# Sixty-four small attention heads: one at a time, or in groups of four of one batch

## The chip, the cores and the metric

The kernel runs on one core of one Trainium2 chip. A core has TensorE (PE in the profile; its weight loads are PEld), VectorE (DVE), ScalarE (ACT), GpSimd (POOL) and SyncE (SP, which here only issues DMAs). Each engine works through its own queue of instructions in order, and engines wait for each other by semaphores. SBUF and PSUM are its memories of 128 partitions; PSUM has eight banks of 512 float32 per partition. The metric is the device time of one execution in microseconds (us), the median of several runs.

## The reference

A Macaron block: half a feed-forward stack (two layers of local attention and a gated MLP), a global causal attention, and the same half stack again, each on a layer norm. Only the global attention changes here: 4 batches, 1024 positions, 16 heads of 8 columns, so 64 pairs of batch and head.

```
x = x + 0.5 * ffn(layernorm(x)); x = x + attn(layernorm(x), Wq, Wk, Wv, Wo); x = x + 0.5 * ffn(layernorm(x))

def attn(x, Wq, Wk, Wv, Wo):                  # B, S, D = 4, 1024, 128;  H, hd = 16, 8
    q, k, v = ((x @ W.T).reshape(B, S, H, hd).transpose(0, 2, 1, 3) for W in (Wq, Wk, Wv))
    q, k = rope(q), rope(k)
    scores = einsum('bhqd,bhkd->bhqk', q, k) / sqrt(hd)
    attn = softmax(where(causal, scores, min), axis=-1)
    out = einsum('bhqk,bhkd->bhqd', attn, v).transpose(0, 2, 1, 3).reshape(B, S, D)
    return out @ Wo.T
```

## The kernel before

The program runs one stage after the other: layer norm, two feed-forward layers, layer norm, the projections of the global attention, its 64 heads (the head stage), the output projection, and again layer norm and two layers. The feed-forward layers aren't touched.

*Projections* (a loop over the four batches). TensorE makes q, k and v, VectorE and GpSimd turn q and k by their positions, and ScalarE and VectorE write each float32 value as three bfloat16 parts. `store_parts(b)` has SP store these parts to DRAM (`scratch`, twelve DMAs), and ScalarE may overwrite the parts of the next batch only when those DMAs have landed. `load_stacks(i, u)` loads a head's nine parts by nine parts back, as a stack of 72 rows for queries (`qst`) and one for keys (`kst`), so that one bfloat16 product of the stacks gives float32 scores; `stack_tail` fills rows 72 to 95. SP loads the first four heads between `store_parts(0)` and `store_parts(1)`.

*Head stage.* Each head is done in a first pass that finds the maximum of each row, and a second one that takes exponentials:
- First pass, twelve jobs (`max_job`, L769 and L772 on TensorE): a query tile of 128 rows against up to 512 keys, with the causal mask added on the diagonal by a product with the identity, into one bank of `psr`. VectorE takes the maximum of each (L1145). There are two banks in turn.
- Five small VectorE instructions split the 8 maxima of a partition into three bfloat16 parts (`split_maxima`, L1167 to L1181); TensorE turns them (L826), VectorE copies them (L1154, `nT`), and SP stores them as three further rows of the query stack (`store_max`, L504).
- Second pass, eight jobs (`exp_job`, L783 and L786): a key tile against all queries from it on, up to 1024 columns, into a pair of banks (`ps_qk` or `ps_s`, in turn). ScalarE takes the exponential of each (L1393) into `pT`.
- `products` (L800): the exponentials times the values (8 columns and one of ones). An output has 9 partitions, and TensorE can work on four column groups of 32 at once: here key tiles 0 to 3 (or 4 to 7) of one head stand in the four groups of `acc`. Three blocks of four such float32 products make a head. ScalarE copies `acc` (L1403), TensorE turns it back in eight transposes (L836), and VectorE adds up the four groups, inverts and multiplies (`finish`, L1188 to L1194).

TensorE's order in a head is a list (`ORDER`): jobs of head i in the first pass stand between jobs of head i-2 in the second. The loop body holds four heads and runs 15 times.

Of the kernel before, what the change touches and what calls it, by code (L numbers as in the profile page):

```python
# [8 lines left out]
BF16 = mybir.dt.bfloat16  # L9
# [4 lines left out]
P = 128  # L14
# [13 lines left out]
STACK = 96  # L28
# [4 lines left out]
TURN = 4  # L33
CHUNKS = [(i, c) for i in range(NT) for c in range(1 + i // 4)]
# [22 lines left out]
def program(nc, x, wqkv, qkscale, wo, w1, w2, cols, rope_cos, rope_sin, bandmask, identb_d, identf_d,  # L57
            gw, g_cos, g_sin, causal, stack_tail, out):
    ctx = ExitStack()
    with ctx:  # L60
# [3 lines left out]
        def sem(name):  # L64
# [60 lines left out]
                 for t in (qT[:].rearrange("p b j q -> p (b j q)"), oT[:].rearrange("p j b q -> p (j b q)"))]  # L125
        kst, qst = [t[:].rearrange("p a u k -> p (a u k)").bitcast(BF16).rearrange("p (u t) -> p u t", u=TURN)
                    for t in (pr, prT)]
# [3 lines left out]
        pT = [t1[:, 0, :], t1[:, 1, 0:896], t2[:, 0, 0:768], t2[:, 1, 0:640],  # L131
              qkn[:, 0, 0:512], qkn[:, 0, 512:896], qkn[:, 1, 0:256], qkn[:, 1, 256:384]]
        acc = psr[:, 2:4, :]
        acc_sb = sqk
        causal_s = sb("causal_s", [P, 2, P], BF16)
        vh = sb("vh", [P, 2, NT, VW])
        nm = sb("nm", [P, 2, 2, NT])
        nres = sb("nres", [P, 2, NT])
        nparts = sb("nparts", [P, 2, 3, NT], BF16)
        nT = sb("nT", [3 * NT, 2, P], BF16)  # L140
        osum = sb("osum", [P, 2, NT, VW])
        orec = sb("orec", [P, 2, NT])
# [69 lines left out]
        N_MEMSET = 12  # L212
# [13 lines left out]

        st_in = [sem(f"st_in{u}") for u in range(TURN)]
        tail_in = sem("tail_in")
        p1_ps = one("p1_ps", len(CHUNKS))
        p1_max = one("p1_max", len(CHUNKS))  # L230
        nm_done = one("nm_done", 1)
        n1_done = one("n1_done", 1)
        r1_done = one("r1_done", 1)
        n2_done = one("n2_done", 1)
        n3_done = one("n3_done", 1)
        nT_ps = one("nT_ps", 1)
        nT_sb = one("nT_sb", 1)
        nT_in = [sem(f"nT_in{u}") for u in range(TURN)]
        p2_ps = one("p2_ps", NT)
        p2_exp = one("p2_exp", NT)  # L240
        vh_done = one("vh_done", 1)
        pv_ps = one("pv_ps", 2)
        acc_done = one("acc_done", 1)
        fin_ps = one("fin_ps", 1)
        osum_done = one("osum_done", 1)
        orec_done = one("orec_done", 1)
        o_done = one("o_done", 1)
# [10 lines left out]
                       esum_done, rsum_done, y1_done, hc_done, hn_done, glu_done, yo_done, p1_max, nm_done, n1_done,  # L258
                       r1_done, n2_done, n3_done, nT_sb, vh_done, osum_done, orec_done, o_done],
            "scalar": [rn_log, rn_done, sq_done, qkt_sb, pt_sb, o2_sb, v_sb[0], v_sb[2], v_sb[3], exp_done, hq_done, lnv_done, rstd_done,  # L260
                       gelu_done, p2_exp, acc_done],
            "tensor": [qk_ps, v_ps, qkt_ps, pt_ps, o2_ps, s_ps, wo_ps, mean_ps, var_ps, g_ps, a_ps, w2_ps,
                       p1_ps, nT_ps, p2_ps, pv_ps, fin_ps],
# [41 lines left out]
        def head_steps(eng, step):  # L305
            for i in range(TURN):
                step(i, i)
            with eng.Fori(1, HEADS // TURN) as g:
                for u in range(TURN):
                    step(g * TURN + u, u)  # L310
            for u in range(3):
                step(HEADS + u, u)

        def live(i, back):

            return not isinstance(i, int) or back <= i < HEADS + back

        def ring1(i, u):

            jobs = [("max", i, c) for c in range(len(CHUNKS))] if live(i, 0) else []  # L320
            if live(i, 1):
                jobs.insert(8, ("nT", i - 1, 0))
            first = (u + 1) % 2 if not isinstance(i, int) or i else 0
            return [(*job, (first + n) % 2) for n, job in enumerate(jobs)]

        def ring1_free(eng, i, jobs, n):

            if n < 2:
                kind, head, c = "max", i - 1, len(CHUNKS) - 2 + n
                if isinstance(head, int) and head < 0:  # L330
                    return
            else:
                kind, head, c, _ = jobs[n - 2]
            need(eng, p1_max if kind == "max" else nT_sb, 0, head, c + 1)

        def ring2(i, u):

            jobs = [("exp", i - 2, kt) for kt in range(NT)] if live(i, 2) else []
            if live(i, 3):
                jobs.insert(4, ("fin", i - 3, 0))  # L340
            first = (u + 1) % 2 if not isinstance(i, int) or i > 2 else 0
            return [(*job, (first + n) % 2) for n, job in enumerate(jobs)]

        def ring2_free(eng, i, jobs, n):

            if n < 2:
                kind, head, c = "exp", i - 3, NT - 2 + n
                if isinstance(head, int) and head < 0:
                    return
            else:  # L350
                kind, head, c, _ = jobs[n - 2]
            need(eng, p2_exp if kind == "exp" else osum_done, 0, head, c + 1)

# [38 lines left out]

        def turn_at(i, u, per, first):

            if isinstance(i, int):
                return (i // TURN) * per + first
            return (i - u) * (per // TURN) + first


        @block.sync
        def _(sp):
# [72 lines left out]
            for u in range(TURN):  # L476
                sp.dma_start(kst[3 * 3 * GD:STACK, u, :], stack_tail[0]).then_inc(tail_in, 16)

# [11 lines left out]
            def load_stacks(i, u):  # L490

                if live(i, TURN):
                    need(sp, pv_ps, 0, i - TURN + 1, 0)
                src = scratch[0, bass.ds(i, 1), :, :, :].rearrange("o j d t -> (o j d) t").unsqueeze(0)
                sp.dma_start(qst[0:9 * GD, u, :], src.broadcast_to([3, 3 * GD, S])).then_inc(st_in[u], 16)
                sp.dma_start(qst[9 * GD:STACK, u, :], stack_tail[1]).then_inc(st_in[u], 16)
                for j in range(3):
                    sp.dma_start(kst[3 * GD * j:3 * GD * (j + 1), u, :],
                                 scratch[1, bass.ds(i, 1), j, :, :].broadcast_to([3, GD, S])).then_inc(st_in[u], 16)

            def store_max(i, u):

                need(sp, nT_sb, 0, i, 1)
                sp.dma_start(qst[9 * GD:9 * GD + 3, u, :], nT[:, u % 2, :]).then_inc(nT_in[u], 16)  # L504

            def head_step(i, u):
                if live(i, 0):
                    load_stacks(i, u)
                if live(i, 2):
                    store_max(i - 2, (u - 2) % TURN)  # L510


            store_parts(0)
            for u in range(2):
                sp.wait_ge(gparts_out[u], 96 * 2)
            for i in range(TURN):
                load_stacks(i, i)
# [4 lines left out]
            for i in range(TURN - 2):  # L522
                store_max(i, i)
            with sp.Fori(1, HEADS // TURN) as g:
                for u in range(TURN):
                    head_step(g * TURN + u, u)
            for i in range(HEADS, HEADS + 2):
                head_step(i, i % TURN)
# [15 lines left out]
        def _(pe):  # L544
# [215 lines left out]
            pe.wait_ge(tail_in, 16 * TURN)  # L760
# [3 lines left out]
            def max_job(i, u, c, bank):  # L764

                t, half = CHUNKS[c]
                lo, hi = half * 512, min((t + 1) * P, (half + 1) * 512)
                diag = hi == (t + 1) * P
                last = pe.matmul(psr[:, bank, 0:hi - lo], qst[0:STACK, u, t * P:(t + 1) * P], kst[0:STACK, u, lo:hi],  # L769
                                 start=True, stop=not diag)  # L770
                if diag:
                    last = pe.matmul(psr[:, bank, hi - lo - P:hi - lo], identb[:], causal_s[:, 0, :], start=False, stop=True)  # L772
                last.then_inc(p1_ps.sem, 1)

            def exp_job(i, u, kt, bank):

                if kt == 0:
                    pe.wait_ge(nT_in[u], turn_at(i, u, 16, 16))
                where = (ps_qk, ps_s)[bank]
                n = S - kt * P  # L780
                for lo in range(0, n, 512):
                    hi = min(n, lo + 512)
                    last = pe.matmul(where[:, lo // 512, 0:hi - lo], kst[0:STACK, u, kt * P:(kt + 1) * P],  # L783
                                     qst[0:STACK, u, kt * P + lo:kt * P + hi], start=True, stop=lo > 0)
                    if lo == 0:
                        last = pe.matmul(where[:, 0, 0:P], identb[:], causal_s[:, 1, :], start=False, stop=True)  # L786
                last.then_inc(p2_ps.sem, 1)

            def products(i, u, part, half):


                if part == 0 and half == 0:
# [10 lines left out]
                if half == 1:  # L803
                    last.then_inc(pv_ps.sem, 1)
# [761 lines left out]
```

## Time and profile before

| | us |
|---|---|
| median of three runs (2496.71 to 2507.28) | 2497.23 |
| the profiled execution, its own time | 2509.04 |
| its span, first to last instruction | 2507.3 |
| first feed-forward half, with its norms | about 20 to 880 |
| projections | about 880 to 952 |
| head stage | 952 to 1636.7 |
| rest: output projection, norm, second half | 1636.7 to 2507.3 |

Times within the span are counted from its first instruction. A busy share of an engine is a mean over stages with different limits; for this change only the stretch from 880 to 1640 us counts. A row of the timeline gives an instruction's start and how long it took; on TensorE the next instruction starts before the one before it has ended, so that what it occupies is read from start to start.

### The profile page before, as it was taken

To read this page: it belongs to the slowest core of one execution; us is meant where nothing else is said; L and a number is where in the kernel's file an instruction comes from. 1 tells how busy PE (TensorE), PEld (TensorE's weight loads), DVE (VectorE), ACT (ScalarE), POOL (GpSimd) and SP (SyncE) were. 2 spreads that over 40 slices of the span, in tenths; PEclk is the share of its full clock that TensorE was granted. 3 is DMA by queue.
4 is the path that set the end of the run, shared out by engine and by line. 5 is a ranking of instruction groups with operands and counts; after the bars stand their busy time and mean duration, and the time that the engine had idled before them with its cause. 6 is when DMAs were issued, how large, how long until landed. Compare 5 with 4: busy or idle time off the path is not lost. (4 is left out here: it accounts for less than half of the span.)

```text
span 2507.3 us, 52491 instructions
## 1 busy us (share of the span) xinstructions
PE 2192.4 (87%) x17232; PEld 1134.3 (45%) x17232; DVE 1786.3 (71%) x2855; ACT 1494.4 (60%) x3102; POOL 982.4 (39%) x844
## 2 busy tenths in 40 slices
PE   4799999999998767999999999866999999999986
PEld 2455555555554233444444444323555555555553
DVE  3677777777776367777777777536777777787772
ACT  4567767767767323555555555525667667677663
POOL 0666657666665020000000000005766666666660
PEclk9899999999999877999999999969999999999997
DMA  3011011110101021111111111000111011110011
GB/s 93 20 25 22 21 25 37 30 31 21 25 21 22 29 81 54 34 34 34 34 35 34 34 35 35 18 28 18 24 22 24 21 41 27 31 25 21 21 24 38
DMA packets 58213, 78.17 MB, mean 31 GB/s; under 512 B 9684, under 2 KB 28968, under 8 KB 58120
## 3 DMA queue, kind: packets, MB, share of 16 engines
q1 hardware_dynamic: 58120, 76.95, 11.8%
q8 instruction: 56, 0.92, 0.1%
q14 instruction: 37, 0.30, 0.0%
HBM read 34.06 MB, written 8.39 MB: 17 GB/s over the span
## 5 line engine op out<-in xcount | busy, mean ns | idle before, releaser
L1145 DVE TENSOR_REDUCE nm<-psr 128x1 f32<-128x512 f32 (+3 forms) x768 | 415.6, 555 | 156.4 <-PE psr L772 127.7
L1461 POOL TENSOR_TENSOR pr<-pr,psum_e 128x512 f32<-128x512 f32 x256 | 261.5, 1043 | 434.9 <-DVE psum_e L932 434.9
L1474 POOL TENSOR_TENSOR t<-qkn,rope_n 128x512 f32<-128x512 f32 x256 | 395.4, 1567 | 83.6 <-DVE qkn L954 83.6
L1443 POOL TENSOR_TENSOR rope_n<-ropec,scl 128x128 f32<-128x128 f32 x32 | 16.2, 507 | 758.5 <-DMA scl<-qkscale 758.5
L1309 ACT ACTIVATE prT<-psr 128x512 f32<-128x512 f32 x256 | 142.8, 595 | 262.4 <-PE psr L631 261.4
L769 PE MATMUL psr<-pr,prT 96*128 96x512 bf16 (+3 forms) x768 | 256.8, 336 | 44.2 <-DVE nm L1145 32.1
L1321 ACT ACTIVATE pr<-ps,nmax 128x128 f32<-128x128 f32 x1024 | 278.6, 390 | 5.3 <-DVE nmax L982 4.8
L586 PE MATMUL ps<-wqkv_s,hs 128*128 128x512 f32 x512 | 248.2, 608 | 25.8 <-DVE hs L919 9.1
L1393 ACT ACTIVATE t<-ps 128x1024 f32<-128x1024 f32 (+3 forms) x256 | 207.2, 863 | 103.5 <-PE ps L783 103.4
L1480 POOL TENSOR_TENSOR t<-t 128x512 f32<-128x512 f32 x128 | 221.0, 1726 | 88.8 <-DVE t L964 80.6
L1393 ACT ACTIVATE qkn<-ps 128x512 f32<-128x512 f32 (+3 forms) x256 | 105.8, 437 | 209.4 <-PE ps L786 203.6
L783 PE MATMUL ps<-prT,pr 96*128 96x512 bf16 (+3 forms) x768 | 227.5, 332 | 0.9 <-ACT qkn L1393 0.8
L945 DVE TENSOR_REDUCE ss<-sqk 128x16 f32<-128x1024 f32 x128 | 155.3, 1213 | 95.4 <-ACT sqk L1278 95.4
L982 DVE TENSOR_REDUCE nmax<-ps 128x8 f32<-128x1024 f32 x128 | 156.1, 1219 | 93.5 <-PE ps L617 93.2
L964 DVE TENSOR_TENSOR t<-qkn,rope_n 128x1024 f32<-128x1024 f32 x128 | 194.3, 1518 | 0.1
L1278 ACT ACTIVATE sqk<-ps 128x1024 f32<-128x1024 f32 x128 | 132.7, 1036 | 96.3 <-PE ps L586 96.3
L612 PE MATMUL ps<-mask,identb 128*128 (+1 forms) x256 | 94.3, 388 | 83.2 <-ACT kT L1299 81.1
L586 PEld LDWEIGHTS ps<-wqkv_s,hs 128*128 128x128 f32 x512 | 98.0, 194 | 150.9 <-issue 137.5
L929 DVE TENSOR_REDUCE psum_e<-pr 128x8 f32<-128x1024 f32 x128 | 154.4, 1206 | 12.1 <-ACT pr L1321 12.1
L954 DVE SCALAR_TENSOR_TENSOR qkn<-rn,ps 128x1024 f32<-128x1024 f32 x128 | 156.0, 1219 | 8.5 <-ACT rn L1287 5.4
L599 PE MATMUL psr<-identf,t 128*128 128x128 f32 x1024 | 149.9, 284 | 12.0 <-POOL t L1480 9.1
L631 PE MATMUL psr<-identf,pr 128*128 128x128 f32 x1024 | 148.1, 283 | 12.9 <-POOL pr L1461 12.7
(145 smaller groups left out, 4360.8 us busy)
## 6 DMA issues: line engine op xcount, KB each, us to landing
vprev<-vown SPq DMA_DIRECT2D x260, 128.0 KB, 2.3
prT<-scratch SPq DMA_DIRECT2D x64, 144.0 KB
pr<-scratch SPq DMA_DIRECT2D x192, 48.0 KB
wqkv_s<-wqkv SPq DMA_DIRECT2D x4, 768.0 KB, 4.4
scratch<-qT SPq DMA_DIRECT2D x24, 128.0 KB, 2.3
scratch<-oT SPq DMA_DIRECT2D x24, 128.0 KB, 2.3
prT<-stack_tail SPq DMA_DIRECT2D x64, 48.0 KB
prT<-x SPq DMA_DIRECT2D x8, 256.0 KB, 3.2
```

Of the source, the lines that this page charges most:

```text
L586: last = pe.matmul(ps_qk[:, j, :], hs[:, s, :], wqkv_s[:, j * INNER:(j + 1) * INNER], start=True, stop=True)
L769: last = pe.matmul(psr[:, bank, 0:hi - lo], qst[0:STACK, u, t * P:(t + 1) * P], kst[0:STACK, u, lo:hi], start=True, stop=not diag)
L783: last = pe.matmul(where[:, lo // 512, 0:hi - lo], kst[0:STACK, u, kt * P:(kt + 1) * P], qst[0:STACK, u, kt * P + lo:kt * P + hi], start=T ...
L954: dve.scalar_tensor_tensor(out=qkn[:, u, :].rearrange("p (h d) -> p h d", d=FD), in0=rn[:].unsqueeze(2).broadcast_to([P, 2 * FH, FD]), sca ...
L964: dve.tensor_tensor(t1[:, u, :].rearrange("p (a h d) -> p a h d", a=2, d=FD), qkn[:, u, :].rearrange("p (a h d) -> p a h d", a=2, d=FD), r ...
L982: dve.tensor_reduce(nmax[:, b % 2, :], ps_s[:].rearrange("p a (u k) -> p (a u) k", k=P), axis=AX, op=ALU.max, negate=True).then_inc(max_do ...
L1145: dve.tensor_reduce(nm[:, u % 2, half, t:t + 1], psr[:, bank, 0:cols_n], axis=AX, op=ALU.max, negate=True).then_inc(p1_max.sem, 1)
L1321: last = act.activation(pr[:, u, j, :], ps_s[:, j // 4, (j % 4) * P:(j % 4 + 1) * P], ACT.Exp, bias=nmax[:, u, j:j + 1])
L1393: act.activation(pT[c], (ps_qk, ps_s)[bank][:].rearrange("p a q -> p (a q)")[:, 0:n], ACT.Exp, scale=float(GD) ** -0.5).then_inc(p2_exp.se ...
L1461: pool.tensor_tensor(half, half, psum_e[:, b % 2, 1, 4 * h:4 * h + 4].unsqueeze(2).broadcast_to([P, 4, P]), ALU.mult).then_inc(p_norm.sem, 1)
L1474: pool.tensor_tensor(dst, src, tab, ALU.mult).then_inc(t2_done.sem, 1)
L1480: pool.tensor_tensor(t1[:, u, INNER:], t1[:, u, INNER:], t2[:, u, INNER:], ALU.add).then_inc(rotk_done.sem, 1)
```

## The change

Four heads of one batch make a group, and there are 16 groups. Jobs of the first pass hold up to 1024 columns in a pair of banks (22 a group, in place of 48); those of the second pass hold one bank (39 a group, in place of 32). In `products` the four column groups of `acc` now belong to the four heads of the group, and all eight key tiles of a head add up in its own column group: twelve blocks of four products a group, each with one width in its four products. So the copy of `acc`, its transposes, the split of the maxima, their turn and their copy come once a group (`acc` in two halves), and the sum over column groups is gone. The loop is unrolled: `order` merges a stream of the second pass with one of the first pass, each in proportion to its summed cost. Stacks are three groups deep in place of four heads, some of them in buffers that were free in this stage; the copies of values go from VectorE to GpSimd.

```diff
+GROUP = 4
+GROUPS = HEADS // GROUP
+DEEP = 3
+MAX_JOBS = [(t, tuple(range(c, c + n))) for t in range(NT) for n in ((4, 4, 2, 2)[t] if t < 4 else 1,) for c in range(0, GROUP, n)]
+EXP_JOBS = ([job for kt in (0, 1) for job in [(kt, (c,), 0, 512) for c in range(GROUP)] + [(kt, (c,), 512, S - kt * P) for c in range(GROUP)]]
...
+FIRST = [[job[0] for job in EXP_JOBS].index(kt) for kt in range(NT)] + [len(EXP_JOBS)]
+EARLY = 6
...
+        def exp_stream(i):
...
+            jobs = [(0.17 + 0.00083 * len(heads) * (hi - lo), [("exp", i, k)]) for k, (kt, heads, lo, hi) in enumerate(EXP_JOBS)]
...
+            if i > 0:
+                jobs[2][1].append(("pv", i - 1, 6, 1))
+                jobs[4][1].append(("pv", i - 1, 7, 1))
+                jobs[6][1].append(("acc", i - 1, 1))
+                jobs[8][1].append(("fin", i - 1, 1))
+            if i < GROUPS:
+                for kt in range(6):
+                    late = FIRST[kt + 1]
+                    if kt < 4:
+                        jobs[late + 1][1].append(("pv", i, kt, 0))
+                    jobs[late + (3 if kt < 5 else 1)][1].append(("pv", i, kt, 1))
+                jobs[FIRST[4] + 2][1].append(("acc", i, 0))
+                jobs[FIRST[5] + 1][1].append(("fin", i, 0))
+            return jobs
+        def max_stream(i):
...
+            own = [(cost[k], [("max", i + 1, k)]) for k in range(EARLY if i >= 0 else 0, len(MAX_JOBS))] if i + 1 < GROUPS else []
+            early = [(cost[k], [("max", i + 2, k)]) for k in range(EARLY)] if i + 2 < GROUPS else []
+            if own:
+                own[-1][1].append(("split", i + 1, 0))
+                for op in range(1, 4):
+                    (early[op - 1] if early else own[-1])[1].append(("split", i + 1, op))
+                (early[2] if early else own[-1])[1].append(("nT", i + 1))
+            return own + early
...
-            for i in range(TURN):
-                load_stacks(i, i)
+            for g in range(2):
+                load_ones(g)
+                load_stacks(g)
             with sp.Fori(1, B) as b:
                 store_parts(b)
...
+            load_ones(2)
+            load_stacks(2)
+            store_max(0)
+            for i in range(GROUPS):
+                if 1 <= i < GROUPS - 2:
+                    load_stacks(i + 2)
+                if i + 1 < GROUPS:
+                    store_max(i + 1)
...
+            def store_max(g):
+                sp.wait_ge(nT_sb, g + 1)
+                for c in range(GROUP):
+                    sp.dma_start(qst[g % DEEP][9 * GD:9 * GD + 3, c, :], nT[3 * NT * c:3 * NT * (c + 1), g % 2, :]).then_inc(nT_in[g % 2], 16)
...
+            def products(g, kt, half):
...
+                pe.wait_ge(p2_exp, exp_count(g, FIRST[kt + 1] - 1))
+                lo = max(kt * P, half * 512)
+                for c in range(GROUP):
+                    last = pe.matmul(acc[32 * c:32 * c + VW, half, lo - half * 512:512], vh[:, g % 2, c, kt, :],
+                                     pT(kt, (c,), lo - kt * P, (half + 1) * 512 - kt * P), start=(kt == 0),
+                                     stop=(kt == 4 * half + 3), skip_group_check=True)
+                last.then_inc(pv_ps if half else pv_lo, 1)
...
-            dve.memset(acc, 0.0).then_inc(zero_done, 1)
...
+            dve.wait_ge(grot, 4 * B + 2)
+            dve.memset(acc[:], 0.0).then_inc(zero_done, 1)
```

SP's queue between the stored parts of batch 0 and those of batch 1, before; in a row the target stands left of the arrow, and a group's shape is that of one DMA:

```order
L487 DMA scratch<-oT 16x8x512 x6
L495 DMA prT<-scratch 72x1x1024
L496 DMA prT<-stack_tail 24x1024
L498 DMA pr<-scratch 24x1x1024 x3
...
L518 UNCONDITIONAL_BRANCH
L518 ISA
L487 ISA
L487 DMA scratch<-qT 16x8x512
```

The three loads stand there four times, once for each of four heads. The same place in the changed kernel:

```order
L542 DMA scratch<-oT 16x8x512 x6
L548 DMA pr<-stack_ones 3x1024 x4
L557 DMA prT<-scratch 72x1x1024
L559 DMA pr<-scratch 24x1x1024 x3
...
L548 DMA vown<-stack_ones 3x1024 x4
L557 DMA qkn<-scratch 72x1x1024
L559 DMA vown<-scratch 24x1x1024 x3
...
L577 UNCONDITIONAL_BRANCH
L577 ISA
```

The two kinds of loads from `scratch` now stand there eight times, the stores of batch 1 still behind them.

TensorE around the turn of the maxima, before, in the loop (`psr<-identb,nparts` is the turn; `psr<-pr,prT` a job of the first pass, `ps<-prT,pr` one of the second, `psr<-t,vh` a block of products):

```order
L769 MATMUL psr<-pr,prT 128x256
L772 MATMUL psr<-causal_s,identb 128x128
L54 REGISTER_ALU
L800 MATMUL psr<-t,vh 9x512
L800 MATMUL psr<-t,vh 9x384
L800 MATMUL psr<-t,vh 9x256
L800 MATMUL psr<-t,vh 9x128
L54 REGISTER_ALU x2
L826 MATMUL psr<-identb,nparts 24x128
L783 MATMUL ps<-prT,pr 128x512
```

And in the changed kernel, in one of its groups (the first pass is in `psr` at L837, the second at L858, products at L874):

```order
L874 MATMUL ps<-t,gel 9x512 x4
L837 MATMUL psr<-vown,qkn 128x384
L838 MATMUL psr<-causal_s,identb 128x128
L837 MATMUL psr<-vown,qkn 128x384
L838 MATMUL psr<-causal_s,identb 128x128
L845 MATMUL psr<-identb,nparts 96x128
L858 MATMUL ps<-oT,qT 128x384
L861 MATMUL ps<-causal_s,identb 128x128
```

The turn stood behind a block of products; it now stands right behind a job of the first pass. VectorE's side of it, before (L1167 to L1181 is the split, L1188 to L1194 the finish, L1154 the copy):

```order
L1181 TENSOR_TENSOR nparts<-nres,nparts 128x8
L54 REGISTER_ALU
L1145 TENSOR_REDUCE nm<-psr 128x1
L54 REGISTER_ALU
...
L1188 TENSOR_REDUCE osum<-ps 128x72
L1192 RECIPROCAL orec<-osum 128x8
L1194 REGISTER_ALU
L1194 TENSOR_TENSOR y_mid<-osum,orec 128x64
L1154 COPY nT<-psr 24x128
```

and in the changed kernel:

```order
L1195 CAST nparts<-nm 128x4x8
L1185 TENSOR_REDUCE nm<-psr 128x4
L1198 TENSOR_TENSOR nres<-nm,nparts 128x32
L1185 TENSOR_REDUCE nm<-psr 128x4
L1201 CAST nparts<-nres 128x4x8
L1185 TENSOR_REDUCE nm<-psr 128x2
L1204 TENSOR_TENSOR nparts<-nres,nparts 128x4x8
L1211 COPY nT<-psr 96x128
```

Before, three reduces and the finish stood between the end of the split and the copy; now the copy follows the split's last step.

## Rows read from the trace of the kernel before

**Rows 1.** Busy time by stretch: us from:to, length, busy (count) by engine, clock, DMA
```profile
880.00:952.00 72.00, 44.10 (x126) 21.95 (x125) 49.62 (x47) 16.80 (x16) 19.68 (x8) 0.78 0.29 85
952.00:985.00 33.00, 26.12 (x130) 9.95 (x131) 24.99 (x63) 8.81 (x13) 0.00 (x0) 0.66 0.19 49
985.00:1600.00 615.00, 582.26 (x4349) 254.54 (x4349) 457.34 (x1309) 339.83 (x536) 0.00 (x0) 1.00 0.11 34
```

**Rows 2.** Waits, 985 to 1600 us: who for whom, total, times, longest
```profile
ACT qkn L1393 <- PE ps L786: 192.8, 120, 2.3
```

**Rows 3.** Timeline of one head: start, length, engine, line, output and inputs
```profile
1202.42 1.04 PE L836 MATMUL ps<-identf,sqk 128*128 128x128 f32 x8
...
1203.30 0.27 PE L769 MATMUL psr<-pr,prT 96*128 96x256 bf16 x1
...
1204.58 0.39 PE L783 MATMUL ps<-prT,pr 96*128 96x512 bf16 x1
...
1204.80 0.22 PE L786 MATMUL ps<-causal_s,identb 128*128 128x128 bf16 x1
...
1204.86 0.38 PE L769 MATMUL psr<-pr,prT 96*128 96x512 bf16 x1
...
1205.06 0.60 ACT L1393 ACTIVATE qkn<-ps 128x512 f32<-128x512 f32 x1 [2.29 <-PE ps L786]
...
1205.17 1.05 PE L800 MATMUL psr<-t,vh 128*9 128x512 f32 x8
...
1206.15 0.34 PE L783 MATMUL ps<-prT,pr 96*128 96x384 bf16 x1
...
1214.87 0.39 PE L783 MATMUL ps<-prT,pr 96*128 96x512 bf16 x1
```

**Rows 4.** Groups by form, 985 to 1600 us: count, busy us, mean ns
```profile
L1145 DVE TENSOR_REDUCE nm<-psr 128x1 f32<-128x512 f32 x358 | 242.3, 689 | 60.4 <-PE psr L772 41.6 <-PE psr L769 12.8
L800 PE MATMUL psr<-t,vh 128*9 128x512 f32 x600 | 124.3, 595 | 0.0
L800 PE MATMUL psr<-t,vh 128*9 128x128 f32 x120 | 23.2, 275 | 0.0
```

**Rows 5.** Groups of the whole span: a reduce of 1024 columns, the clearing of `acc`
```profile
L982 DVE TENSOR_REDUCE nmax<-ps 128x8 f32<-128x1024 f32 x128 | 156.1, 1219 | 93.5 <-PE ps L617 93.2
L1094 DVE MEMSET psr<- 128x1024 f32 x1 | 0.9, 912 | 0.2 <-issue 0.2
```

**Rows 6.** Timeline of the projections: SP's queue (SPq) and ScalarE's wait
```profile
905.30 0.89 SPq L495 DMA_DIRECT2D prT<-scratch  x1
906.26 0.43 SPq L496 DMA_DIRECT2D prT<-stack_tail  x1
906.73 2.25 SPq L498 DMA_DIRECT2D pr<-scratch  x3
...
920.00 4.43 SPq L487 DMA_DIRECT2D scratch<-qT  x6
...
926.48 1.06 ACT L1378 ACTIVATE qT<-t 128x1024 bf16<-128x1024 f32 x1 [15.08 <-DMA scratch<-qT]
```

**Rows 7.** Timeline: the first two maxima of the head stage
```profile
954.32 0.62 DVE L1145 TENSOR_REDUCE nm<-psr 128x1 f32<-128x128 f32 x2
```

**Rows 8.** Timeline: first store of turned maxima, and the product that needs it
```profile
967.30 0.82 SPq L504 DMA_DIRECT2D prT<-nT  x1
...
970.05 0.63 PE L783 MATMUL ps<-prT,pr 96*128 96x512 bf16 x1
```

**Rows 9.** Timeline: last finish of the head stage
```profile
1636.50 0.23 DVE L1194 TENSOR_TENSOR y_mid<-osum,orec 128x64 f32<-128x64 f32 x1
```

**Rows 10.** Timeline of a feed-forward layer: one instruction a step
```profile
329.91 0.68 DVE L1036 TENSOR_TENSOR hc<-y_att,psr 128x512 f32<-128x512 f32 x1
...
376.77 0.68 DVE L1036 TENSOR_TENSOR hc<-y_att,psr 128x512 f32<-128x512 f32 x1
...
423.24 0.68 DVE L1036 TENSOR_TENSOR hc<-y_att,psr 128x512 f32<-128x512 f32 x1
```

More of the change, by code:

```diff
@@ L326, in ring1_free @@
[L326 to L352, printed above, removed]
+        def upto(eng, signal, count):
+            if count > 0:
+                eng.wait_ge(signal, count)
+        def exp_stream(i):
+            if i < 0:
+                return []
+            jobs = [(0.17 + 0.00083 * len(heads) * (hi - lo), [("exp", i, k)]) for k, (kt, heads, lo, hi) in enumerate(EXP_JOBS)]
+            if i == GROUPS:
+                jobs = [(0.0, []) for _ in range(10)]
+            if i > 0:
[12 more added lines that the diff above has]
+            return jobs
@@ new lines, in order @@
+        def order(i):
+            streams = [exp_stream(i), max_stream(i)]
+            whole = [sum(cost for cost, _ in stream) for stream in streams]
+            placed = []
+            for s, stream in enumerate(streams):
+                at = 0.0
+                for n, (cost, names) in enumerate(stream):
+                    placed.append((at / whole[s] if whole[s] else n / 100, s, n, names))
+                    at += cost
+            return [name for _, _, _, names in sorted(placed, key=lambda p: p[:3]) for name in names]
@@ L775, in exp_job @@
-            def exp_job(i, u, kt, bank):
-                if kt == 0:
[L778 to L787, printed above, removed]
@@ L789, in products @@
-            def products(i, u, part, half):
-                if part == 0 and half == 0:
-                    need(pe, vh_done, 0, i, 1)
-                    pe.wait_ge(zero_done, 1)
-                    need(pe, acc_done, 0, i, 0)
-                need(pe, p2_exp, 0, i, 4 * part + 4)
-                for kt in range(4 * part, 4 * part + 4):
-                    lo = max(kt * P, half * 512)
-                    c = kt % 4
-                    last = pe.matmul(acc[32 * c:32 * c + VW, half, lo - half * 512:512], vh[:, u % 2, kt, :],
-                                     pT[kt][:, lo - kt * P:(half + 1) * 512 - kt * P],
-                                     start=(part == 0), stop=(part == 1 or half == 0), skip_group_check=True)
-                if half == 1:
-                    last.then_inc(pv_ps.sem, 1)
@@ L1200, in _ @@
+            for kind, g, *k in SCHEDULE:
+                if kind == "max":
+                    maxima_of(g, *k)
+                if kind == "split":
+                    split_maxima(g, *k)
+                if kind == "nT":
+                    keep_turned(g)
+                if kind == "fin":
+                    finish(g, *k)
             with dve.Fori(0, NT // 2) as i:
```

453 lines of the change are left out of this document (230 added, 223 removed).

## Prediction

> **What bounds the kernel now.** I read the busy time by stretch first. In the head stage TensorE is busy for 582 of 615 us at a granted clock of 1.00, VectorE for 457, ScalarE for 340, GpSimd not at all [rows 1]. A busy TensorE is no proof of a bound, since its records overlap, so next come the waits: ScalarE waits 193 us for second-pass products [rows 2], so it is fed by TensorE and does not hold it. Then the timeline of one head, read from start to start. One head takes 1214.87 - 1204.58 = 10.29 us [rows 3], four take 41.16. In it a product of 512 bfloat16 columns occupies TensorE for 0.22 us (1204.58 to 1204.80), the mask of 128 columns for 0.06, a full block of four float32 products for 0.98 (1205.17 to 1206.15) and some 0.09 more at its entry (0.31 in place of 0.22 from 1204.86 to 1205.17); the eight transposes take 0.88 (1202.42 to 1203.30) [rows 3].
>
> So, for four heads: each pass has 18,432 columns of products and 4,096 of masks, 176 times 128 columns at 0.055, or 9.7 us, both passes 19.4; twelve blocks at 1.07 make 12.8; transposes 3.5; turns of the maxima about 0.4. That is 36.1 of 41.16 us: TensorE bounds the stage, and waits take the other 5.1.
>
> **The change, part by part.**
> *Passes.* They keep all their columns on TensorE: still 19.4 us a group.
>
> *Products.* Twelve blocks again, but with one width in each: six of 512 columns, and two each of 384, 256 and 128. A record over 128 columns is 0.320 us shorter than one over 512 [rows 4], so 0.107 per 128; each product has two such records, which gives steps of 0.21. Blocks then take 1.07, 0.86, 0.65 and 0.44 us: 6 x 1.07 + 2 x 1.95 = 10.3. The bounds are 9.9 (in proportion to the width) and 12.8 (no shorter). I take 10.3, as it has measured records behind it.
>
> *Transposes and turns* come once a group: 0.9 and 0.1 in place of 3.5 and 0.4.
>
> TensorE's work is thus 19.4 + 10.3 + 1.0 = 30.7 us a group, where it was 36.1.
>
> *The other engines* stay below that. VectorE: a reduce takes 0.689 us over 512 columns [rows 4] and 1.219 over 1024 [rows 5], so 0.159 + 0.001035 per column; 22 jobs over 18,432 columns make 22.6 us, and split, copy and finish, once a group, about 1.8. ScalarE: 41 instructions of at most 0.60 us [rows 3], under 25. GpSimd gets the copies of values: it does nothing else here, and one over 1024 columns took 19.68 / 8 = 2.5 us [rows 1], an upper end for 256. Were that cover gone, it would be 2.5 us a group.
>
> *Waits that remain.* A bank of the second pass is free again after 0.48 (product start 1204.58 to ScalarE's start 1205.06), 0.60 of exponential and about 0.05: 1.13 us [rows 3]. With two banks TensorE only waits where two jobs and what lies between them fill less than that. Walking the new order with these lengths I find:
> - Behind exponential 8 the transposes of the last group's second half need the bank of exponential 7, and ScalarE does exponential 6, the copy of `acc` and exponential 7 first: 1.2 us.
> - The turn of the maxima follows the first-pass job (2 x 384 columns) whose reduce comes before the split's last step. TensorE waits for that reduce (0.159 + 768 x 0.001035 = 0.95), the step (0.16) and hand-overs (0.3): 1.35 us. Before, a block and three reduces lay between.
> - Narrow second-pass jobs with no block between them (exponentials 14, 15, 20, 28, 34): 0.1 to 0.5 each, 1.2 in all. The first half's transposes: 0.3.
> Together about 4.1, so a group takes 34.8 us, where four heads took 41.16. The bounds for the waits are 0 (30.7 a group) and 6, the 5.1 of now with about one for the turn's chain on top (36.7).
>
> *Turned maxima, SP.* Four DMAs now follow the copy. The first store of before was issued at 967.30, and its rows were used at 970.05 [rows 8], so one takes at most 2.75 us; three more issues at 0.82 make 5.2. Between the turn and the next group's first exponential TensorE has 6.1 us of work, so this is covered by under a microsecond. A later landing would add its excess to each group.
>
> *Stacks, SP.* This runs on the path. SP loads eight heads, no longer four, ahead of the stores of batch 1, for which ScalarE already waits 15 us [rows 6]. Four heads took 920.00 - 905.30 = 14.7 us; without the tail DMA (0.43, with its gap 0.48) a head takes 3.2. Eight heads and eight rows of ones at 0.46 take 29.3: 14.6 us later. Nothing hides it. The clearing of `acc`, 0.9 us [rows 5], moves behind the projections as well.
>
> *Start of the stage.* The first reduce goes from 954.3 [rows 7] to 969.8. The 22 reduces of group 0 alone take 22.6 us, with hand-overs at a clock that was 0.66 here [rows 1] about 24.5; three more, the split and the turn 3.6; the four DMAs 5.2: the first exponential comes at 1003.
>
> *Its end.* 14 iterations at 34.8 take 487. Iteration 14 has no early first-pass jobs (3.1 us of work less), but its last reduce, split, turn and DMAs lie bare, some 5.7 more: 37.5. Iteration 15 has no first pass: 20.9 of work, and waits for banks with nothing in between, about 27. The last copy, transposes and finish: 3.8. The sum is 1003 + 487 + 37.5 + 27 + 3.8 = 1558, where it was 1636.7 [rows 9]: 78 us less. The profiled execution would go from 2509.0 to 2431. The median of the runs lies 11.8 below the profiled one; taken off there, 2497.2 - 78 gives 2419, which I round to **2420**.
>
> *Unrolling.* In the feed-forward layers a step in the loop took 376.77 - 329.91 = 46.86 us and the next one, in straight code, 46.47 [rows 10]. I count nothing for it, and at most 15 x 0.4 = 6 us of gain. The Trainium skill, "Runtime: NRT & Kernel Launch", Instruction fetch mechanics, says that code is prefetched only in sequence, and that a taken branch to code not held has to fetch it first. By that rule leaving the loop would take a stall out of each pass; the trace shows no more than those 0.4 us, so the sum stands.
>
> **The rivals.**
> 1. *TensorE hardly waits.* If the reduced number of hand-overs a group (from 88 to 64 jobs, turns and transposes) takes most waits away, a group is near 31: 14 x 3.8 and some 5 at the end less, 2360. For it: both other engines have a quarter of slack. Against: the turn directly behind its own reduce, and the transposes behind the copy, are fixed by the order.
> 2. *Waits eat it up.* If products take no less time for narrow widths (+2.5) and waits stay near 6, a group takes 39.2: 14 x 4.4 and 4 more, 2486, about the time before. For it: today's waits are 5.1, and the split, turn and stores now form one chain. Against: the record lengths.
> 3. *The clock falls; slower.* Place: the group's edge, where TensorE waits for the four stores. If these land late and TensorE stands still, the clock may drop as it did with one stream of work (0.66, rows 1), to the lower level of 1.2 GHz. At half speed for a share f of a group it adds 30.7 f. It makes the kernel slower than before from f = 0.18 (78 us over 14 groups is 5.6 each), and at f = 0.25 gives 2527. For it: the cover is under 1 us. Against: the clock was 1.00 over 615 us in which TensorE waited about an eighth of the time, and SP has nothing else to do at the edge.
>
> **How the numbers follow.** My forecast has a chance of 0.63, with a range of its own from 2390 to 2450 (a group from 33 to 37 us). Rival 1 has 0.14, rival 2 0.14, rival 3 0.09. The range for 8 in 10 takes in rival 1's near half and most of rival 2: 2365 to 2475. A change under 0.5%, 12.5 us, can't be told from none here. Faster by more: 0.63 + 0.14 + half of rival 2, 0.84. Within 0.5%: the other half, 0.07. Slower: 0.09.
>
> **What would show it.** In the profile after: first reduce of the stage near 970; first exponential near 1003; a steady group of 34 to 36 us at a clock of 1.00; blocks of products from 0.4 to 1.1 us by their width; TensorE waiting about 1.3 us at each turn and 1.2 at the second-half transposes; the stage's end near 1558. It is wrong if narrow blocks are as long as wide ones, if TensorE waits for the stored maxima at each group's edge, or if the clock there is below 1.

## The result, and the profile after

The changed kernel takes 2439.44 us (median of 4 runs, 2437.66 to 2443.17), the kernel before beside it 2498.04: ratio 0.976, 95% interval 0.9733 to 0.9786. It is 58.6 us faster, where 78 were forecast, and its time lies inside the stated range (2365 to 2475). The profiled execution took 2437.66 us, with a span of 2435.5.

Executions differ in code that the change does not touch, so I measure the projections and the head stage by themselves: from SP's first store of the parts of batch 0 to the last finish. The store before, on SP's queue in the trace of before:

```profile
895.76 3.87 SPq L487 DMA_DIRECT2D scratch<-qT  x6
```

From there to the end of [rows 9] are 741.0 us. The same in the changed kernel, SP's queue first (start, length, engine, line, output and input), with the loads that answer to [rows 6], the first turned maxima of [rows 8] and later ones, one store to a group (rows left out are marked):

```profile
887.69 3.86 SPq L542 DMA_DIRECT2D scratch<-qT  x6
...
897.27 1.21 SPq L548 DMA_DIRECT2D pr<-stack_ones  x4
...
924.52 4.46 SPq L542 DMA_DIRECT2D scratch<-qT  x6
...
989.66 3.03 SPq L566 DMA_DIRECT2D prT<-nT  x4
1027.09 2.92 SPq L566 DMA_DIRECT2D qkn<-nT  x4
1063.81 2.98 SPq L566 DMA_DIRECT2D oT<-nT  x4
1098.93 2.98 SPq L566 DMA_DIRECT2D prT<-nT  x4
1134.05 2.98 SPq L566 DMA_DIRECT2D qkn<-nT  x4
...
1450.14 2.98 SPq L566 DMA_DIRECT2D qkn<-nT  x4
1486.92 2.98 SPq L566 DMA_DIRECT2D oT<-nT  x4
1525.63 2.92 SPq L566 DMA_DIRECT2D prT<-nT  x4
```

VectorE's timeline gives the first reduce [rows 7], the first turn and the last finish [rows 9], TensorE's the first exponential's product [rows 8]:

```profile
961.75 2.72 DVE L1185 TENSOR_REDUCE nm<-psr 128x4 f32<-128x512 f32 x3
...
989.42 0.22 DVE L1211 COPY nT<-psr 96x128 bf16<-96x128 bf16 x1 [0.49 <-PE psr L845]
...
1563.73 0.29 DVE L1220 TENSOR_TENSOR y_mid<-ps,orec 128x128 f32<-128x128 f32 x1
```
```profile
993.99 0.61 PE L858 MATMUL ps<-prT,pr 75*128 75x512 bf16 x1 [1.35 <-DMA prT<-nT]
```

The stage is now 1564.02 - 887.69 = 676.3 us, 64.7 less. The loads of eight heads take 924.52 - 897.27 = 27.25 us, where four took 14.7 [rows 6]. A steady group takes 1134.05 - 1098.93 = 35.12 us, where four heads took 41.16. Four distances are not steady: 37.43 for the first (989.66 to 1027.09), 36.72 for the second, 36.78 from 1450.14, 38.71 for the last.

Within one steady group, TensorE's timeline shows a block of each width and the two places where waits were forecast:

```profile
1206.57 1.05 PE L874 MATMUL ps<-y_in,gel 128*9 128x512 f32 x8
1208.33 0.83 PE L874 MATMUL ps<-t,gel 128*9 128x384 f32 x8
...
1211.96 0.62 PE L874 MATMUL ps<-y_in,gel 128*9 128x256 f32 x8
1213.44 0.41 PE L874 MATMUL ps<-t,gel 128*9 128x128 f32 x8
1216.77 0.66 PE L884 MATMUL ps<-identf,sqk 128*128 128x128 f32 x4 [0.52 <-ACT y_in L1427]
...
1238.89 0.23 PE L845 MATMUL psr<-identb,nparts 128*96 128x128 bf16 x1 [1.24 <-DVE nparts L1204]
```

The steps of 0.21 us between widths are those of the forecast, and the 1.24 us at the turn are near its 1.35. What the forecast lacked stands in the granted clock by stretch (from:to, length, busy (count) of PE, PEld, DVE, ACT, POOL, clock, DMA share, GB/s), to be read against [rows 1]:

```profile
970.00:1005.00 35.00, 30.84 (x117) 12.08 (x117) 27.16 (x32) 5.80 (x10) 0.00 (x0) 0.50 0.10 36
1005.00:1040.00 35.00, 33.11 (x249) 13.49 (x246) 20.99 (x27) 19.25 (x37) 0.40 (x1) 0.91 0.03 9
1040.00:1530.00 490.00, 451.76 (x3637) 191.83 (x3635) 322.60 (x424) 297.11 (x568) 5.23 (x13) 0.99 0.09 33
1450.00:1455.00 5.00, 4.89 (x28) 1.77 (x26) 2.75 (x5) 1.96 (x4) 0.00 (x0) 0.67 0.04 8
1530.00:1545.00 15.00, 13.65 (x68) 3.54 (x70) 0.55 (x2) 9.27 (x18) 0.00 (x0) 0.65 0.01 1
```

TensorE starts the stage at 0.50, the lower of its two levels (1.2 GHz), and returns there at the end. In the middle it falls twice (at about 1030 and 1450), each time for a few us and behind a turn of the maxima. The two distances with a fall, 36.72 and 36.78, are 1.6 longer than the steady ones.

### The profile page after: what moved, and what is told of

Its sections match the earlier page's. It is cut to its first block and busy times, and to the rows that moved or that the text cites. A ratio compares the mean times of both kernels' runs of the same rounds, so it can differ in the third digit from the quotient of the medians.

```text
span 2435.5 us, 47172 instructions
## 1 busy us (share of the span) xinstructions
PE 2105.3 (86%) x16800; PEld 1087.2 (45%) x16800; DVE 1677.2 (69%) x1943; ACT 1471.3 (60%) x3182; POOL 986.5 (41%) x861
## 5 line engine op out<-in xcount | busy, mean ns | idle before, releaser
L1185 DVE TENSOR_REDUCE nm<-psr 128x1 f32<-128x640 f32 (+6 forms) x352 | 354.0, 1028 | 169.0 <-PE psr L838 167.4
L1427 ACT ACTIVATE y_in<-ps 128x512 f32<-128x512 f32 x320 | 182.4, 596 | 123.6 <-PE ps L861 101.4
L1427 ACT ACTIVATE t<-ps 128x512 f32<-128x512 f32 (+2 forms) x304 | 152.7, 529 | 136.5 <-PE ps L861 103.8
L1537 POOL COPY gel<-y_att 128x256 f32<-128x256 f32 x16 | 6.4, 402 | 529.8 <-PE ps L874 529.8
L659 PE MATMUL psr<-identf,t 128*128 128x128 f32 x1024 | 150.1, 284 | 12.6 <-POOL t L1519 9.4
L707 PEld LDWEIGHTS psr<-prT,vprev 128*64 128x64 f32 x2048 | 107.8, 138 | 111.4 <-issue 111.4
L1024 DVE TENSOR_TENSOR t<-t 128x512 f32<-128x512 f32 x128 | 93.0, 726 | 81.4 <-POOL t L1513 80.4
```

Of the source, the lines that this page charges most:

```text
L1185: dve.tensor_reduce(nm[:, g % 2, heads[0]:heads[0] + len(heads), t], where[:, :, 0:(t + 1) * P] if 2 <= t < 4 else flat, axis=AX, op=ALU.m ...
L1427: act.activation(pT(kt, heads, lo, hi), exp_slot(("exp", g, k))[:, 0:len(heads) * (hi - lo)].rearrange("p (c n) -> p c n", c=len(heads)), ...
```

## The experiments

Medians of before differ from comparison to comparison (2498 to 2508), so kernels are set against each other by their ratios to before, and by the distances in their profiles.

**The kernel before, again.** No edit.

> The kernel before, profiled once more. Theory A: the first profiled execution of before (2509.0 us, 11.8 above the median) was longer by chance in code that the change does not touch, so the sum made against it mixed two executions. Then this one shows a time near 2498, the head stage (first store of the parts to its last finish) again within 3 us of 741.0, and the missing 10 us before the stage. Theory B: the excess lay in the head stage itself; then the stage takes some 730 us here, and the gain of the change in the stage is 54, not 64.7 us.

It took 2493.49 us. SP's queue and VectorE's timeline in this trace:

```profile
889.39 3.86 SPq L487 DMA_DIRECT2D scratch<-qT  x6
```
```profile
1629.53 0.22 DVE L1194 TENSOR_TENSOR y_mid<-osum,orec 128x64 f32<-128x64 f32 x1
```

The stage took 1629.75 - 889.39 = 740.4 us, against 741.0: theory A. All else took 2491.7 - 740.4 = 1751.3 us, against 2507.3 - 741.0 = 1766.3 in the first execution and 2435.5 - 676.3 = 1759.2 in the changed kernel. That part varies by 15 us without any change; the stage by 0.6. Of the 15 us, 6.4 lay ahead of the stage and 8.6 behind it, not all ahead as theory A had it.

**SP loads one group, not two, ahead of batch 1's stores.**

```diff
-            for g in range(2):
-                load_ones(g)
-                load_stacks(g)
+            load_ones(0)
+            load_stacks(0)
             with sp.Fori(1, B) as b:
...
+            load_ones(1)
+            load_stacks(1)
+            store_max(0)
             load_ones(2)
```

> The changed kernel, but SP loads only group 0 (four heads) between the stores of batch 0 and batch 1; group 1 is loaded after the projections, then the turned maxima of group 0 are stored, then group 2 is loaded. Theory A (the loads lie on the path, as the forecast had it): the first reduce comes 13 to 14.7 us earlier, the kernel takes 2425 to 2427 us. Theory B (the projections would have waited anyway, or group 1 now comes late for the first-pass jobs in front of the first exponential): 2436 to 2441.

2426.35 us, ratio 0.9693 (0.9641 to 0.9745). VectorE's timeline and SP's queue:

```profile
946.49 2.72 DVE L1186 TENSOR_REDUCE nm<-psr 128x4 f32<-128x512 f32 x3
...
976.08 0.69 DVE L1186 TENSOR_REDUCE nm<-psr 128x4 f32<-128x512 f32 x1 [6.03 <-PE psr L839]
```
```profile
888.65 3.87 SPq L542 DMA_DIRECT2D scratch<-qT  x6
...
966.28 2.19 SPq L559 DMA_DIRECT2D vown<-scratch  x3
```

The first reduce comes 57.84 us after the anchor, not 74.06: the loads lie on the path, theory A, by 16.2 us. Then theory B takes 6.0 back: group 1's last stack lands late and the first reduce of group 1 waits. The stage is 10.2 us shorter.

**The split's last steps together.**

```diff
-                    (early[op - 1] if early else own[-1])[1].append(("split", i + 1, op))
+                    (early[0] if early else own[-1])[1].append(("split", i + 1, op))
```

> The changed kernel, but VectorE does the last three steps of the split of the maxima directly behind the reduce of the first early first-pass job, not one behind each of three. Theory A (TensorE waits 1.24 us at each turn because the split's last step stands behind the reduce of the job in front of the turn): that wait goes to 0.5 or less, a steady group takes 34.1 to 34.5 us in place of 35.12, the kernel 2425 to 2431. Theory B (the two first-pass slots and VectorE's pace set it; the wait goes to the next first-pass job): a group stays at 35.0 to 35.2, the kernel at 2436 to 2441.

2421.23 us, ratio 0.9667 (0.9621 to 0.9714). TensorE's timeline at one turn:

```profile
1234.88 0.22 PE L845 MATMUL psr<-identb,nparts 128*96 128x128 bf16 x1
...
1236.10 0.34 PE L837 MATMUL psr<-qT,oT 72*128 72x384 bf16 x1 [0.78 <-DVE nm L1185]
```

The turn no longer waits, but the next first-pass job does, 0.78 us. A steady group takes 34.65 us, 0.47 less: between the theories. The clock is 1.00 all through:

```profile
1040.00:1510.00 470.00, 441.99 (x3584) 188.48 (x3584) 319.52 (x415) 293.09 (x560) 5.23 (x13) 1.00 0.10 34
```

**The second half's transposes two jobs later.**

```diff
-                jobs[8][1].append(("fin", i - 1, 1))
+                jobs[10 if i < GROUPS else 8][1].append(("fin", i - 1, 1))
```

> The changed kernel, but the transposes of the last group's second half stand behind exponential job 10, not 8 (behind the first block of products, which gives ScalarE time). Theory A (TensorE waits 1.2 us there for ScalarE, which does the copy of the sums in between): a steady group takes 34.0 to 34.6 us, the kernel 2423 to 2431. Theory B (ScalarE's work in that stretch is the same, so the next exponential jobs wait instead): 35.0 to 35.2, the kernel 2436 to 2441.

2434.93 us, ratio 0.9735 (0.9686 to 0.9784). SP's queue, and the clock behind one turn:

```profile
1100.91 2.98 SPq L566 DMA_DIRECT2D prT<-nT  x4
1135.64 2.98 SPq L566 DMA_DIRECT2D qkn<-nT  x4
1171.97 3.36 SPq L566 DMA_DIRECT2D oT<-nT  x4
```
```profile
1135.00:1140.00 5.00, 4.85 (x29) 2.09 (x29) 2.86 (x5) 1.96 (x4) 0.00 (x0) 0.69 0.04 8
```

Ordinary groups take 34.73 us (1100.91 to 1135.64), 0.39 less, but five take 36.33 (1135.64 to 1171.97): behind their turn the clock falls, and that eats the gain. Neither theory had this.

**Transposes four times over.**

```diff
-                for t in range(4):
+                for t in 4 * list(range(4)):
```

> The changed kernel with each of a group's eight transposes of products done four times over (32 a group, as many as four heads had before). Theory A (the head stage is TensorE's, so doing them once a group is worth their time): 24 more at 0.11 us are 2.6 us a group; a steady group 37.4 to 38.0, the kernel 2475 to 2485. Theory B (they stand where TensorE waits for banks anyway): a group under 36.0, the kernel under 2455.

2463.51 us, ratio 0.9847 (0.9818 to 0.9876). The profiled execution, 2479.01, lies where theory A put it; the other three (2458 to 2467) lie below, and no trace tells why. SP's queue in the profiled one decides for theory A:

```profile
1110.27 2.98 SPq L566 DMA_DIRECT2D prT<-nT  x4
1147.90 2.98 SPq L566 DMA_DIRECT2D qkn<-nT  x4
```

A group takes 37.63 us, 2.51 more for 2.64 us of transposes (24 at 0.11). They lie on the path. TensorE's timeline at a turn, and the clock over the stage:

```profile
1222.65 0.23 PE L845 MATMUL psr<-identb,nparts 128*96 128x128 bf16 x1 [1.24 <-DVE nparts L1204]
```
```profile
1040.00:1560.00 520.00, 487.55 (x3995) 229.69 (x3994) 325.96 (x421) 299.78 (x572) 5.60 (x14) 1.00 0.09 31
```

The turns wait 1.24 us as in the changed kernel, and here the clock falls behind none of those between the first and the last.

**Blocks widened to 512 again, twice.** First by further products behind each narrow one:

```diff
+                    n, extra = (half + 1) * 512 - lo, 512 - ((half + 1) * 512 - lo)
+                    while extra:
+                        w = min(n, extra)
+                        last = pe.matmul(acc[32 * c:32 * c + VW, half, 512 - w:512], vh[:, g % 2, c, kt, :],
...
+                        extra -= w
```

> The changed kernel with every block of products widened to 512 columns again: behind a narrow product come further products of its own last columns until 512 are done (its sums are then too large; only the time counts). Theory A (narrow widths save TensorE 0.21 us per 128 columns of a block, 2.5 us a group, on the path): a steady group 37.4 to 38.2 us, the kernel 2475 to 2487. Theory B (the products' time lies beside ScalarE's or VectorE's work): under 36.0, the kernel under 2455.

2510.36 us, ratio 1.0042 (1.0026 to 1.0058). SP's queue:

```profile
1112.63 2.98 SPq L566 DMA_DIRECT2D prT<-nT  x4
1153.08 2.98 SPq L566 DMA_DIRECT2D qkn<-nT  x4
```

A group takes 40.45, 5.3 more, twice what was expected. Then, in the first half alone, by wide products:

```diff
+                    wide = half == 0
-                    last = pe.matmul(acc[32 * c:32 * c + VW, half, lo - half * 512:512], vh[:, g % 2, c, kt, :],
-                                     pT(kt, (c,), lo - kt * P, (half + 1) * 512 - kt * P), start=(kt == 0),
+                    last = pe.matmul(acc[32 * c:32 * c + VW, half, (0 if wide else lo - half * 512):512], vh[:, g % 2, c, kt, :],
+                                     pT(kt, (c,), 0, 512) if wide else pT(kt, (c,), lo - kt * P, (half + 1) * 512 - kt * P), start=(kt == 0),
```

> The changed kernel with the three narrow blocks of the first half as one product of 512 columns per head (they also add columns that the mask excludes, so the sums are wrong; only the time counts). In the earlier widening, further products of the same column group stood behind each narrow one, and a group took 5.3 us more, not 2.5. Theory A (that was the further products of one column group running one after another; a wide product costs by its width): 6 times 128 columns at 0.21 are 1.3 us; a steady group 36.2 to 36.6, the kernel 2456 to 2464. Theory B (a column costs twice what I took, also in wide products): 37.5 to 38.0, the kernel 2478 to 2490.

2450.32 us, ratio 0.9782 (0.9743 to 0.982), some 6 us under theory A's range. SP's queue:

```profile
1109.13 2.98 SPq L566 DMA_DIRECT2D prT<-nT  x4
1145.53 2.98 SPq L566 DMA_DIRECT2D qkn<-nT  x4
```

A group takes 36.40 us, 1.28 more: 6 x 0.213, inside theory A's 36.2 to 36.6. The width term is right and on the path, as far as these six steps go; the other six, of the second half, were not widened by themselves. That the first form cost twice as much goes with theory A here (products of one column group running one after another); this was not tried by itself.

**Idle products where TensorE stands still.**

```diff
+            fill(psr[:, 3, 0:256], 40)
             pe.wait_ge(gv_sb, 2 * B + 2)
...
                     max_job(g, *k)
+                    if (kind, g, *k) in ITERATIONS[0]:
+                        fill(ps_qk[:, 0, 0:256], 3)
...
+                        fill(psr[:, 2 - 2 * (RING1.index(("nT", g)) % 2), 0:256], 36 if g else 16)
```

> The changed kernel with idle products of 256 columns, whose results nobody reads, where TensorE stands still: 40 behind the last projection, 3 behind each first-pass job ahead of the first exponential, 16 behind group 0's turn and 36 behind group 15's. Theory A (the stretches ahead of the first exponential and at the last group's edge cost time because TensorE's clock falls to 0.50 there): the clock stays at 1.00 there, the first two groups take 35 to 36 us in place of 37.4 and 36.7, the part behind the last store 35 to 36 in place of 38.4; the kernel 2429 to 2434. Theory B (the clock is low but VectorE and the stores set the time there): 2437 to 2442. Theory C (the idle products themselves run at half clock and get in the way): 2442 to 2450.

2426.06 us, ratio 0.9696 (0.9664 to 0.9729). Clock by stretch, and SP's queue:

```profile
980.00:1005.00 25.00, 22.57 (x172) 13.10 (x170) 22.55 (x29) 2.13 (x4) 0.00 (x0) 1.00 0.14 50
```
```profile
997.78 3.03 SPq L566 DMA_DIRECT2D prT<-nT  x4
1029.36 2.92 SPq L566 DMA_DIRECT2D qkn<-nT  x4
1064.48 2.98 SPq L566 DMA_DIRECT2D oT<-nT  x4
...
1380.54 2.98 SPq L566 DMA_DIRECT2D oT<-nT  x4
1417.22 2.98 SPq L566 DMA_DIRECT2D prT<-nT  x4
```

At full clock the first distance is 31.58 us, not 37.43: theory A for the start. It is less than a steady group because no blocks and no transposes of a group before stand in it. The second is 35.12, not 36.72, but this is no clear gain: two distances with a fall are left as before, one of them now the twelfth (36.68, from 1380.54) in place of the second. The stage as a whole is 7.5 us shorter (668.9, not 676.3): the first store comes 1.0 earlier behind the anchor, the first distance gives 5.9, the end 0.4. At the end theory A fails: the idle products raised the clock there only in part (it was 0.91 and 0.75 over 10 us), and the part behind the last store took 37.96 us, not 38.39.

**A longer wait at the turn.**

```diff
+                    for n in range(4):
+                        upto(dve, spare_done, 4 * g + n)
+                        dve.tensor_copy(spare[:], nres[:]).then_inc(spare_done, 1)
                     dve.tensor_tensor(part[:, :, 2, :], nres[:], part[:, :, 1, :], ALU.subtract).then_inc(n3_done, 1)
```

> The changed kernel with four copies of 128 x 32 on VectorE ahead of the split's last step, so that TensorE waits about 0.9 us longer at each turn. In the changed kernel the clock fell behind the turn in 2 of 15 groups, in the run with the transposes later in 5, in the run with the split's steps together in none. Theory A (TensorE's standing still at the turn is what lets the clock fall; a fall costs 1.6 us): falls in most groups, a group 36.0 in those without and 37.6 in those with one, the kernel 2462 to 2475. Theory B (the falls have nothing to do with that wait): two or three falls as before, a group 35.9 to 36.1, the kernel 2450 to 2458.

2468.03 us, ratio 0.984 (0.9817 to 0.9863). TensorE's timeline at one turn, and the clock behind it:

```profile
1185.19 0.23 PE L847 MATMUL psr<-identb,nparts 128*96 128x128 bf16 x1 [1.97 <-DVE nparts L1209]
```
```profile
1185.00:1190.00 5.00, 4.80 (x29) 2.11 (x29) 2.90 (x6) 1.97 (x4) 0.00 (x0) 0.69 0.04 10
```

The wait is 0.73 us longer; groups without a fall take 35.86, those with one 37.2 to 38.7. Falls come behind 12 of the 14 turns between the first and the last, where the changed kernel had two. Theory A: a longer stand at the turn brings more falls, and in the runs without that wait (the split together) there are none between the first and the last. The wait alone does not decide, though: with the transposes four times over the wait was the same 1.24 us, and the clock did not fall there.

**The best version**, in two steps: the split together, the transposes later, and the loads two heads at a time in SP's gaps between stores; then the gaps from the first batch on, and idle products ahead of the first exponential and ahead of the last group's. SP's loads in the second step, against the changed kernel:

```diff
-            for g in range(2):
-                load_ones(g)
-                load_stacks(g)
-            with sp.Fori(1, B) as b:
-                store_parts(b)
+            load_ones(0)
+            load_stacks(0, (0, 1))
+            store_parts(1)
+            load_stacks(0, (2, 3))
+            store_parts(2)
+            load_ones(1)
+            load_stacks(1, (0, 1))
+            store_parts(3)
...
+            load_stacks(1, (2, 3))
+            store_max(0)
```

> The changed kernel with three edits: group 0's stacks are loaded two heads at a time in the gaps of about 8 us that SP has between the stores of batches 1, 2 and 3, all others behind the projections; the split's steps together, as in the run on the split; the second half's transposes behind exponential job 10. Theory A (the edits add up: the first reduce 28 us earlier, a group 34.3, no fall of the clock in the steady part): 2392 to 2402. Theory B (group 1's stacks, which now come last, hold TensorE up ahead of the first exponential, as in the run on the loads, by 10 us and more, or the clock falls in every third group): 2405 to 2416.

> The best so far (loads in SP's gaps, split's steps together, transposes later) with two edits: the gaps are used from the first batch on, so that half of group 1 is loaded ahead of the last batch's stores; and the idle products of the run on the clock ahead of the first exponential, with 22 more ahead of the last group's first exponential. Theory A (the two are independent of the rest): the 5.3 us wait for group 1's stacks goes, the first iterations run at full clock (another 4 to 6), the last part 3 less; 2387 to 2393. Theory B (with full clock the stretch ahead of the first exponential still lasts as long, since VectorE's reduces set it, and the gap loads delay the stores): 2395 to 2404.

The first step took 2401.64 us, ratio 0.9605 (0.9581 to 0.963). The first reduce comes 53.7 us after the anchor, 20.4 earlier and not 28: in the last three batches ScalarE now waits for GpSimd's work of the projections and no longer for the stores. The first reduce of group 1 still waits 5.26 us. The second took 2396.45 us, ratio 0.9559 (0.9536 to 0.9583). That median lies in theory B's range, but the stage is 12.3 us shorter (647.0 to 634.7), which is theory A's size: 6.5 ahead of the first store, 5.1 in the first distance, and only 0.9 of the 3 expected behind the last store. Clock in the second step:

```profile
980.00:1005.00 25.00, 23.69 (x181) 10.00 (x179) 19.14 (x24) 15.96 (x30) 0.00 (x0) 1.00 0.13 50
1040.00:1490.00 450.00, 426.38 (x3461) 180.76 (x3453) 305.69 (x400) 282.89 (x540) 5.21 (x13) 1.00 0.09 33
```

A steady group takes 34.26 us, and none has a fall. This is faster than both kernels of the case.

## Why the prediction was right, and what it missed

*Passes, products, transposes.* Right, on the path: steps of 0.21 us by width (1.28 measured for six), transposes 2.51 for 2.64. Of the 6.0 us between 41.16 and 35.12 the runs thus show 3.8; the other six steps, the turns and what the waits lost make up the rest, and stand in no run by themselves.

*Waits that remain.* The turn was forecast at 1.35 (its three terms make 1.41) and measured 1.24. The transposes' wait was forecast at 1.2, and their record shows 0.52. Taking a wait away did not return it all: 0.47 for the turn's 1.24, as the next job on the same two slots then waits 0.78, and 0.39 for the transposes'. The group came to 35.12 against 34.8.

*GpSimd.* The upper end was 2.5 us; a copy took 0.40, and no engine waited for one in the steady part.

*Stacks and start.* The path was right, and that the loads lay on it was shown; they were also avoidable, as SP had gaps of some 8 us between batches. The first reduce moved by 74.06 - 58.56 = 15.5 us against the 15.5 forecast, but that it fits to a tenth is luck. The loads took 27.25 us, not 29.3, so the stores of batch 1 came 12.6 later behind the anchor, not 14.6. Then ScalarE, which waits for these stores, started later behind them:

```profile
935.45 1.06 ACT L1413 ACTIVATE qT<-t 128x1024 bf16<-128x1024 f32 x1 [31.82 <-DMA scratch<-qT]
```

That is 10.9 us after the first of them (924.52), where it was 6.5 before (920.00 to 926.48, [rows 6]). Some 2 us of this stayed to the end of the projections and filled the gap. It goes with the loads: without group 1's, the stores of batch 1 came 13.4 earlier and the first reduce 16.2. Why the stores took longer to land behind more loads, no run tells. The first exponential stands 106.3 us behind the anchor, where 1003 - 895.76 = 107.2 was said.

*Its end: the terms that were mis-sized.* "14 iterations at 34.8 take 487" measured 1486.92 - 989.66 = 497.26. Of the 10.3 us, eleven steady distances account for 3.5, the two with a fall of the clock for 3.9, the first, 37.43, for 2.6, and rounding for the rest. In the first, two errors met: at full clock it takes 31.58, and the cold clock put 5.85 on top. Iteration 14 was 38.71, not 37.5. "27" and "3.8" with the 5.2 of stores ahead made 36.0, and 38.4 were measured; there the clock was 0.65 over 15 us. The idle products raised it in part and gave back 0.4, so how much of the 2.4 is the clock's stays open. Together 13.9 us, all but 0.2 of the stage's miss (1558 - 895.76 = 662.2 against 676.3).

*The subtraction from the median.* It stood on one profiled execution; the second showed that the stage was typical and the excess lay outside. The 6.1 us between 64.7 and 58.6 lie in the parts that vary by 15 us, within the interval of the ratio (0.0027 either way, 6.6 us).

*The rivals.* Rivals 1 and 2 are refuted by the group of 35.12. Rival 3 named the right mechanism at a neighbouring place: not the stores at the group's edge (the next group's first product waits for none in the steady part) but the turn ahead of them, and at a small size, 1.6 us in 2 of 14 groups. At the last group's edge, where nothing covers the stores, both came together: a wait of 2.29 us at the turn, 2.74 ahead of the first product of the last second pass (1529.85), and a clock of 0.50 from 1530 to 1540. The Trainium skill, "TensorE: Matmul & The Clock Gate", A second HAM failure mode: psum-queue depth-cycling, says that pauses between groups of products, made by cycling through PSUM banks, can let the clock swing between its levels. These traces agree that short pauses go with such swings, though here the pause is a wait for VectorE's split and not for a bank: 2, 5 and 12 falls as the order or that wait changed, and none between the first and the last turn once the split stood together.

*Unrolling.* Counted at nothing; no run here separates it, so what leaving the loop gave or cost is not shown.

## What to carry to other kernels

Price a stage by its steady period, but work out its first and last periods apart: they have other work in them and, behind a stretch in which TensorE stood still, another clock. A wait removed in a ring of two buffers can give back less than half of itself (0.47 of 1.24 here), and a fall of the clock (1.6) can cost more than the wait behind which it comes. A queue's loads that delay stores can be cut into the gaps that the stores leave, as in the best version.

## What was not expected of the hardware

The clock fell behind waits of 1.24 us in some groups and not in others with the same wait: every third group in the run with the transposes later, 2 of 14 in the changed kernel, none in the middle of the stage with the transposes four times over. Why those groups, no run here tells. And idle products ahead of the first exponential, where VectorE sets the pace, did not delay it, and the first distance came out 5.9 us shorter.
